# Slot table of a routed expert layer by one-hot matmuls, one expert's bf16 conversion moved, and another order of the first loads

**Profile.** One profiled execution on the slowest core, in us unless ns is written; L12 is line 12 of the kernel. 1 busy time (PEld: TensorE's weight loads), 2 busy tenths in 40 slices (PEclk: granted clock), 3 DMA queues, 4 the chain that ended last, 5 costly groups with the idle time before them and its releaser, 6 DMA issues.

```text
span 2962.1 us, 45151 instructions; the slowest of 8 cores (2892.7 to 2962.1 us)
## 1 busy us (share of the span) xinstructions
PE 2431.6 (82%) x16176; PEld 1291.9 (44%) x16176; DVE 694.6 (23%) x1261; ACT 1002.3 (34%) x1670; POOL 661.8 (22%) x768
## 2 busy tenths in 40 slices
PE   4999997975999969750199999999999999999920
PEld 2433322232433323220166666666666666667610
DVE  4522144453321223260011111111111111111025
ACT  0355566721456557510022122212222122123200
POOL 0001000010010100002533334333333334334200
PEclk9999999997999989875599999999999999999965
DMA  9899999999999999999871532158926123662146
GB/s 177 145 117 108 150 153 151 141 145 157 109 114 128 122 155 158 158 147 118 134 126 23 195 84 43 23 193 288 299 62 226 22 37 77 209 236 56 17 127 220
DMA packets 110180, 396.06 MB, mean 134 GB/s; under 512 B 49920, under 2 KB 50176, under 8 KB 91408
## 3 DMA queue, kind: packets, MB, share of 16 engines
q0 software_dynamic: 86464, 309.03, 61.5%
q1 hardware_dynamic: 23504, 84.14, 9.4%
HBM read 749.22 MB, written 182.27 MB: 314 GB/s over the span
## 4 chain that ended last, share of the span: by engine, by line
PE 71%; DMA 17%; issue 4%; ACT 3%; DVE 3%; POOL 1%; SPq 0%; another core or an unknown queue 0%; ACTq 0%; DVEq 0%; POOLq 0%
PE sc L753 23%; PE fb L769 11%; PE cV L769 5%; PE cS L769 5%; PE cV L677 4%; PE sc L655 4%; DMA x1s<-X 4%; DMA web<-cc_W 4%; PE fb L576 4%; DMA u_rows<-X 3%; PE fb L579 3%; PE fb L582 3%; PE cS L677 3%; PE fb L586 2%; PE sc L661 1%
## 5 line engine op out<-in xcount | busy, mean ns | idle before, releaser
L753 PE MATMUL sc<-XT,W1C 128*128 128x256 bf16 x5888 | 659.2, 274 | 44.6 <-ACT MID L1290 38.0
L1266 ACT ACTIVATE PR<-sc 128x1024 bf16<-128x1024 f32 (+3 forms) x640 | 560.6, 894 | 380.3 <-PE sc L661 228.3
L1290 ACT ACTIVATE MID<-sc,B1V 128x256 bf16<-128x256 f32 x736 | 336.0, 474 | 994.2 <-PE sc L753 977.6
L753 PEld LDWEIGHTS sc<-XT,W1C 128*128 128x128 bf16 x5888 | 576.7, 98 | 128.2 <-issue 53.9
L769 PE MATMUL fb<-W2C,MID 128*128 128x512 bf16 x1472 | 438.0, 379 | 0.0
L441 POOL DMA_DIRECT2D web<-cc_W x224 | 112.4, 502 | 1113.1 <-DMA web<-cc_W 820.9
L655 PE MATMUL sc<-SL,KT 64*128 64x512 bf16 (+3 forms) x1280 | 234.0, 361 | 68.3 <-ACT PR L1266 65.1
L769 PE MATMUL cV<-W2C,MID 128*128 128x512 bf16 x736 | 279.2, 379 | 0.0
L769 PE MATMUL cS<-W2C,MID 128*128 128x512 bf16 x736 | 279.2, 379 | 0.0
L473 POOL DMA_INDIRECT W2C<-web,WIX x176 | 174.3, 990 | 456.4 <-PE fb L769 453.6
L677 PE MATMUL cV<-PR,VT 128*64 128x512 bf16 (+3 forms) x1280 | 242.2, 376 | 11.7 <-DVE SL L1003 11.0
(11 more groups left out here) (132 smaller groups left out, 1636.9 us busy)
## 6 DMA issues: line engine op xcount, KB each, us to landing
web<-cc_W POOLq DMA_DIRECT2D x224, 512.0 KB, 9.8
X<-xcore SPq DMA_DIRECT2D x24, 512.0 KB, 10.9
WS<-wb SPq DMA_DIRECT2D x5, 2048.0 KB, 28.0
x1s<-X SPq DMA_DIRECT2D x16, 512.0 KB, 16.8
W1C<-cc_W POOLq DMA_DIRECT2D x16, 512.0 KB
FX<-x1s SPq DMA_DIRECT2D x16, 512.0 KB, 3.7
W2C<-cc_W POOLq DMA_DIRECT2D x16, 512.0 KB
FU<-u_rows SPq DMA_DIRECT2D x16, 512.0 KB, 4.8
```

Source lines behind the costliest of these rows:

```text
L753: i = t.matmul(out=banks[hc % 4][:, 0:256], lhsT=W1C[c][:, kc * 512 + (hc % 4) * 128:kc * 512 + (hc % 4) * 128 + 128], rhs=XT[v % 2][:, kc ...
L1266: s.activation(out=PR[u % RING][:].rearrange("p (h c) -> p h c", h=2)[:, :, j * 128:512], in_=sc[u % 2][:].rearrange("p (h c) -> p h c", h ...
L1290: s.activation(out=MID[:, hc * 256:(hc + 1) * 256], in_=banks[hc % 4][:, 0:256], func=AF.Gelu, bias=B1V[n % 2][:, hc:hc + 1]).then_inc(s_g ...
```

**Starting point.**

| what | before |
|---|---|
| time of three runs, median | 2955.97 us |
| the profiled execution's own time | 2963.66 us |
| its span on the slowest core, core 3 | 2962.1 us |
| spans of the 8 cores | 2892.7 to 2962.1 us |
| mean granted clock of TensorE | 0.923 to 0.925 of full speed |

**Task.**

```python
# x: (8, 2048, 1024) f32
h = x; x = x + ln(causal_attention_16_heads(ln(h), Wq, Wk, Wv, Wo))         # first layer
y = ln(x)                                                                     # u: the second layer, itself a block
y = y + causal_attention_16_heads(ln1(y), Wq, Wk, Wv, Wp)
flat = ln2(y); logits = flat @ gate_W + gate_b
top_v, top_i = top_k(logits, 2); w = softmax(top_v)
# expert e of 8: gelu(flat @ W1[e] + b1[e]) @ W2[e] + b2[e], W1 1024x4096, W2 4096x1024
y = y + sum over the two chosen experts of w * expert(flat)
x = x + ln(y)
```

**Modification.** Three parts. The slot table is summed on TensorE: VectorE writes one-hot rows of each pair's slot within its tile (AH, 128x4096) and of its tile number (HT, 128x1472), multiplies HT by the token's numbers and by the weight in three bf16 parts (BV), 32 matmuls with 230 columns sum the products over the pairs, and a few VectorE operations turn the sums into META in SBUF; the 32 scatters, the table in HBM and the read are gone. Of the 224 conversions the last 32, those of expert 7, move from before the loads of expert 0 to between the weight loads of the first six visits, six to a visit, with the pace against the attention's units set from 5/2 to 14/5 of a unit a block. At the start GpSimd's queue waits for the first four tiles of x before it issues the first projection weights; W1 of expert 0 is now loaded with a wait for the chunk two before.

```diff
-PACE = [5 * n // 2 for n in range(224)]
+PACE = [14 * n // 5 for n in range(192)]
...
         def pool(g):
+            for tt in range(4):
+                g.wait_ge(d_x[tt], 16)
             g.dma_start(out=wslot(0), in_=wsrc(aW["k"])).then_inc(d_ws[0], 16)
...
-                    if PACE[n] > 0:
+                    if 0 < n < 192:
                         g.wait_ge(t_c, PACE[n])
...
-            convert(0, 224)
+            convert(0, 192)
...
             for c in range(8):
+                if c >= 2:
+                    g.wait_ge(d_w1[c - 2], 32)
                 load_w1(0, c)
-            g.wait_ge(d_meta0, 16)
             g.wait_ge(v_meta, 1)
-            for tt in range(NT):
-                for k in range(2):
-                    n = tt * 2 + k
-                    g.indirect_dma_start(out=meta_h, out_offset=bass.IndirectOffsetOnAxis(ap=SLI[:, 64 + n:65 + n], axis=0),
-                                         in_=MSRC[:, 2 * n:2 * n + 2], in_offset=None).then_inc(d_ms, 16)
             g.wait_ge(v_ix, 1)
-            g.wait_ge(d_meta, 16)
...
                 if v + 2 < NV:
                     gather_x(v + 2)
+                convert(min(224, 192 + 6 * v), min(224, 193 + 6 * v))
                 if v + 1 < NV:
                     load_w1(v + 1, 0)
...
                     for c in range(1, 8):
                         load_w1(v + 1, c)
+                        if c in (2, 4, 6):
+                            convert(min(224, 192 + 6 * v + c // 2), min(224, 193 + 6 * v + c // 2))
                     for c in range(8):
                         load_w2(v + 1, c)
+                        if c in (2, 5):
+                            convert(min(224, 196 + 6 * v + c // 5), min(224, 197 + 6 * v + c // 5))
...
+            t.wait_ge(v_slot, 1)
+            for j in range(32):
+                i = t.matmul(out=banks[2][:, 0:5 * NTL].rearrange("p (w n) -> p w n", n=NTL),
+                             lhsT=AH[j // 16][:, (j % 16) * 128:(j % 16) * 128 + 128],
+                             rhs=BV.rearrange("p (w j n) -> p w j n", j=32, n=NTL)[:, :, j, :], start=(j == 0), stop=(j == 31))
+            i.then_inc(t_tab, 1)
...
+            for sl in range(2):
+                v.wait_ge(d_ust[sl], 16 * 8)
+            v.wait_ge(d_h2, 16 * NT)
+            for k in range(2):
+                mine(v.tensor_tensor(out=AH[k].rearrange("p (j q) -> p j q", q=128),
+                                     in0=SB[:, 16 * k:16 * k + 16].unsqueeze(2).broadcast_to([128, 16, 128]),
+                                     in1=IOB[:, 0:128].unsqueeze(1).broadcast_to([128, 16, 128]), op=OP.is_equal))
+            mine(v.tensor_tensor(out=ht, in0=SB[:, 32:64].unsqueeze(2).broadcast_to([128, 32, NTL]),
+                                 in1=IOB[:, 128:128 + NTL].unsqueeze(1).broadcast_to([128, 32, NTL]), op=OP.is_equal))
...
+            v.tensor_tensor(out=bv5[:, 4], in0=ht, in1=SB[:, 128:160].unsqueeze(2).broadcast_to([128, 32, NTL]), op=OP.mult).then_inc(v_slot, 1)
...
+            v.wait_ge(t_tab, 1)
...
+            v.tensor_tensor(out=metaf[:, :, 1], in0=tab[:, 4], in1=sums, op=OP.add).then_inc(v_meta, 1)
```

More of the change, by code:

```diff
@@ L119, in build_nc @@
     eb2_h = din("L0_ffn_exp_b2", [NE, D])
-    rc_h = din("cc_route", [128, 256])
-    tok_h = din("cc_tok", [128, NT], I32)
-    meta0_h = din("cc_meta", [128, 2 * NTL], I32)
+    rc_h = din("cc_route", [128, 416])
     upper_h = din("cc_upper", [128, 128], BF16)
@@ L132, in build_nc @@
     h2_h = nc.dram_tensor("h2_rows", [T + 128, D], BF16, kind="Internal").ap()
-    meta_h = nc.dram_tensor("slot_meta", [128 * NTL, 2], I32, kind="Internal").ap()
     web_h = nc.dram_tensor("web", [(NE - 1) * 16 * 128, 4096], BF16, kind="Internal").ap()
@@ L192, in build_nc @@
         ONES = sbx("ONES", [128, 128], BF16)
-        RC = sbx("RC", [128, 256], F32)
-        TOK = sbx("TOK", [128, NT], I32)
+        RC = sbx("RC", [128, 416], F32)
         B1A = sbx("B1A", [128, 256], F32)
@@ L202, in build_nc @@
         VOH = sbx("VOH", [128, NV * 8], F32)
-        MSRC = sbx("MSRC", [128, NT * 4], I32)
+        SB = sbx("SB", [128, 192], BF16)
+        IOB = sbx("IOB", [128, 192], BF16)
+        WF = sbx("WF", [128, 64], F32)
         META = sbx("META", [128, 2 * NTL], I32)
@@ L251, in build_nc @@
         METAF = META[:].bitcast(F32)
-        MSRCF = MSRC[:].bitcast(F32)
+        AH = [FX[0][:].bitcast(BF16), FX[1][:].bitcast(BF16)]
+        HT = FU[0][:].bitcast(BF16)[:, 0:32 * NTL]
+        BV = MID[:, 0:5 * 32 * NTL]
         d_const = sem("d_const")
@@ L264, in build_nc @@
         d_route = sem("d_route")
-        d_meta0 = sem("d_meta0")
         d_zero = sem("d_zero")
@@ L270, in build_nc @@
         d_h2 = sem("d_h2")
-        d_ms = sem("d_ms")
-        d_meta = sem("d_meta")
         d_xg = [sem("d_xg0"), sem("d_xg1")]
@@ L292, in build_nc @@
         v_m = sem("v_m")
+        v_slot = sem("v_slot")
         v_meta = sem("v_meta")
@@ L304, in build_nc @@
         t_rank = sem("t_rank")
+        t_tab = sem("t_tab")
         t_xt = sem("t_xt")
@@ L338, in sp @@
             q.dma_start(out=BOB[:], in_=abo_h.partition_broadcast(128)).then_inc(d_bob, 16)
-            q.dma_start(out=meta_h.rearrange("(p t) c -> p (t c)", p=128), in_=meta0_h).then_inc(d_meta0, 16)
             for sl in range(2):
@@ L381, in sp @@
                     q.dma_start(out=RC[:], in_=rc_h).then_inc(d_route, 16)
-                    q.dma_start(out=TOK[:], in_=tok_h).then_inc(d_route, 16)
                     q.dma_start(out=B1A[:], in_=eb1_h).then_inc(d_route, 16)
@@ L396, in sp @@
                     q.dma_start(out=X[sl][:], in_=x1s_r[tt + 2]).then_inc(d_x[sl], 16)
-            q.wait_ge(d_ms, 16 * 2 * NT)
-            q.dma_start(out=META[:], in_=meta_h.rearrange("(p t) c -> p (t c)", p=128)).then_inc(d_meta, 16)
+            q.wait_ge(t_tab, 1)
             for tt in range(NT):
@@ L442, in convert @@
                                 in_=src[r0:r0 + 128, :]).then_inc(d_cv[n % 2], 16)
-            convert(0, 224)
-            last_row = g.to_reg((NE - 1) * 2048 - 1)
+            convert(0, 192)
+            last_rows = [g.to_reg(e * 2048 - 1) for e in range(1, NE)]
             last_expert = g.to_reg(NE - 1)
@@ L461, in load_w1 @@
                 g.wait_ge(t_h, (v - 1) * 32 + 4 * c + 4)
-                g.indirect_dma_start(out=W1C[c][:], out_offset=None, in_=web_h,
+                g.indirect_dma_start(out=W1C[c][:], out_offset=None, in_=web_h[0:min(v, 7) * 2048, :],
                                      in_offset=bass.IndirectOffsetOnAxis(ap=WIX[:, v * 16 + c:v * 16 + c + 1], axis=0),
-                                     bounds_check=last_row, oob_is_err=False).then_inc(d_w1[c], 16)
+                                     bounds_check=last_rows[min(v, 7) - 1], oob_is_err=False).then_inc(d_w1[c], 16)
             def load_w2(v, c):
@@ L472, in load_w2 @@
                 g.wait_ge(t_y, (v - 1) * 8 + c + 1)
-                g.indirect_dma_start(out=W2C[c][:], out_offset=None, in_=web_h,
+                g.indirect_dma_start(out=W2C[c][:], out_offset=None, in_=web_h[0:min(v, 7) * 2048, :],
                                      in_offset=bass.IndirectOffsetOnAxis(ap=WIX[:, v * 16 + 8 + c:v * 16 + 9 + c], axis=0),
-                                     bounds_check=last_row, oob_is_err=False).then_inc(d_w2[c], 16)
+                                     bounds_check=last_rows[min(v, 7) - 1], oob_is_err=False).then_inc(d_w2[c], 16)
             def load_b2(v):
@@ L714, in pe @@
                     pass
-            t.wait_ge(d_route, 64)
+            t.wait_ge(d_route, 48)
             t.wait_ge(v_m, 1)
@@ L728, in transpose_x @@
                 for k in range(2):
-                    if v == 0:
-                        t.wait_ge(v_meta, 1)
-                    else:
+                    if v >= 1:
                         t.wait_ge(s_gelu, (v - 1) * 32 + 29 + k)
@@ L1057, in dve @@
             v.wait_ge(t_c, 2 * N_UNIT)
-            v.wait_ge(d_route, 64)
+            v.wait_ge(d_route, 48)
             mine(v.memset(ONES[:], 1.0))
@@ L1077, in dve @@
             choose(wk2, m2, oh2)
-            mine(v.tensor_tensor(out=cube(MB[:]), in0=oh1, in1=oh2, op=OP.add))
-            v.wait_ge(v_own, own[0])
+            v.tensor_tensor(out=cube(MB[:]), in0=oh1, in1=oh2, op=OP.add).then_inc(v_m, 1)
             v.tensor_tensor(out=gap, in0=m2, in1=m1, op=OP.subtract).then_inc(v_lg, 1)
-            v.wait_ge(v_lg, 1)
-            mine(v.tensor_copy(out=MSRC[:].rearrange("p (t k c) -> p t k c", k=2, c=2)[:, :, 0, 0], in_=TOK[:]))
-            v.tensor_copy(out=MSRC[:].rearrange("p (t k c) -> p t k c", k=2, c=2)[:, :, 1, 0], in_=TOK[:]).then_inc(v_m, 1)
+            mine(v.tensor_copy(out=IOB[:, 0:128], in_=RC[:, 256:384]))
+            mine(v.tensor_copy(out=IOB[:, 128:128 + NTL], in_=RC[:, 196:196 + NTL]))
+            mine(v.tensor_copy(out=SB[:, 160:192], in_=RC[:, 384:416]))
```

(61 more changed lines are left out.)

**Effect.** The edit saved 3.5% of the run time.

The changed kernel takes 2853.7 us in the profiled run. The ratio is 0.9654, with a 95% interval of 0.9635 to 0.9673: 102 us less.

What follows compares the result with a forecast made beforehand. The prediction took TensorE to bound the kernel nearly everywhere, except while idle for 146.1 us between routing and the first visit. Its terms: 2956 - 108 - 18 - 8 + 8 = 2830 us, range 2798 to 2868.

Steps and rivals of the forecast that it cites:

- "108 us less" between routing and the first visit: TensorE's idle time of 146.1 us between routing and the first visit: first transposes start near 1361 us, 108 us less.
- "18 us" for shorter waits in the second attention's end: Later stores and loads in the second attention: chain waits of 18.7 and 9.8 us shorten by perhaps 18 us together.
- "8 us" at the start: Start of the kernel: x loaded ahead of the weights comes about 10 us earlier, counted as 8 us saved.
- "8 us" for the conversions in the visits: First visits: 32 blocks of conversion there cost 8 us, as only visits also loading a new expert run short.
- The strongest opposite way: First six visits: queued conversions return 147 us as idle TensorE, time 2970 us; chance within 2% 0.05, slower 0.01.

**Why the prediction was right, and where its terms were off.**

It forecast 2830 us, in a range of 2798 to 2868 us, and faster by over 2%; 2854 us was measured. The direction, the place and the main mechanism held. The cause of the gain is the order of transfers ahead of the expert layer: with expert 7's conversions in front, the load of expert 0's 32 MB of f32 could not begin before 1388 us, though the second attention had ended 114 us earlier, and the gathers of the first visit stood behind both. Moved away, the first visit starts 117 us earlier. With the conversions moved and the old scatters kept, the kernel took 0.9758 of its time, 71 us less; with the new table and the conversions left in front it took 0.9953, 14 us less (4 to 24); with both, 102 us less.

- "108 us less" between routing and the first visit: on the profiled core 104.3 us were measured (from 1327.7 to 1468.7 us before, from 1314.6 to 1351.3 us after, the difference of the two stretches). Its parts were right in size: VectorE's large operations took 14.4 us against 15 estimated, TensorE's 32 matmuls ended 6 us after them against 9. What it left out is a wait of 7.2 us of VectorE for the last store of normalised rows, which the change makes it wait for before it writes the one-hot rows; that store took 25.9 us beside the loads of W1.
- The forecast gave one sum for the moved conversions and the new table, and no split. The runs show that they do not simply add. The table alone brings 14 us: TensorE then still idles for 82 us, because the gathered rows follow 16 MB of W1 in one queue and TensorE has them 53 us after their issue. What was in the way was the volume of transfers ahead, more than the time to issue them.
- "18 us" for shorter waits in the second attention's end: right in size. On the profiled core the second attention's first scores begin 4.0 us later than before and its last ones 14.5 us earlier, 18.5 us in all; in the mean of the eight cores it is 20 us. The forecast named two waits of the chain, 18.7 and 9.8 us, and left out the longest, 44.3 us for a store. Behind the last scores 1.4 us were lost, with the transfer engines at 0.99 under the loads of W1.
- "8 us" at the start: the mis-sized term. The row behind it, 17.1 us, names the load of the gate's bias, not x; that VectorE really waited for x is seen after the change, where its first work and TensorE's first transposes come 10.0 us earlier, as forecast. But TensorE then waits 7.2 us for the key weights, which were issued only at 12.9 us and took 25.1 us; the first projections end 3.1 us earlier, and at the start of the second attention nothing is left of it (4.0 us later on this core, 1.4 us earlier in the mean of eight, whose starts differ by up to 19 us). With the weights first again, on one chip, the time is 0.9667 of before against 0.9687 with x first, and the four cores of the chip's quicker die, whose mean varies less, are 1.4 us quicker with the weights first; 8 us the other way would show there (standard deviation between runs under 4 us, six runs each).
- "8 us" for the conversions in the visits: behind the first visit's start the profiled core took 7.4 us more, and a core of the slower die measured with and without the late conversions 11.9 us. That the size fits is luck, for the mechanism was another one. It was above all the second visit that ran short, which has the same expert as the first: 69.6 us instead of 60.5. Only the sixth, 65.6 us instead of 58.9, follows the loads of a new expert, as the forecast had it. The forecast took the room for the conversions from a stretch with the transfer engines at 0.16; in the first visit before, where they begin, the share was 0.94, with W2 of expert 0. So the third late conversion stopped the in-order queue for 37.9 us. The delayed weights still came in time on this core; TensorE waited for ScalarE's activations, which began up to 11 us late while the queue worked off its backlog. Why they were late stays open. From 1430 to 1440 us, after TensorE's short waits there, its granted clock was 0.51, which is its lower level of 1.2 GHz; eight matmuls took 1.87 us there and 1.03 us a moment before. By the Trainium skill, TensorE: Matmul & The Clock Gate, section Part 1: The HAM clock gate, the throttled state is the default and activity releases it; the trace agrees, with 0.51 here and 0.50 in a stretch of 40 us in which TensorE was idle (1410 to 1450 us, the table alone).
- The strongest opposite way, all 147 us of the moved conversions coming back as idle TensorE, needed transfer engines without room. Over these six visits they were at 0.42 of their time before and at 0.72 after. Without the late conversions the kernel stands at 0.9617, against 0.9654 to 0.9701 in the four ratios with them, x or the weights first, so some 11 to 25 us came back on the slowest core, and 1 us in the mean of the quicker die; the slowest core's time spreads as much from run to run.

In the sum, 110 us on the profiled core are 104.3 from routing to the visits and 13.1 ahead of it, less 7.4 behind; the forecast had 108, 26 and 8. Of the 24 us between 2830 and 2854 us, 16 are these differences, 13 of them ahead of routing, and of those 12 the start. The other 8 are in the profiled run of the kernel before, 7.7 us above its median of 2956 us. The split is that of one core: in the mean of the eight cores the slots come 21.4 us earlier and the stretch to the first visit shrinks by 89.8 us, 111.2 us together. Before, all cores began their first visit between 1456 and 1470 us, behind the conversions, though their slots were ready between 1328 and 1348 us, those of the profiled core first of all.

**What to carry to other kernels.**

When an engine idles for long, ask of the transfers in front of it not only which instruction was issued late, but how many bytes lie ahead of the one that is awaited, in its own queue; taking away issue time in front of a full queue mostly moves the wait (the table alone brought 14 us). Work whose result is needed last belongs behind the transfers that are needed first, into a stretch where the transfer engines have room; but a wait in an in-order queue for an earlier background transfer holds up everything behind it (37.9 us here). Letting the first such transfer come only after a large foreground load has passed should avoid that; no run tried it. Look also at what an idle engine really waited for: the queue had stopped, but TensorE's waits ended at ScalarE. A first load put ahead of another gains only up to the point where the other one becomes the wait.

**What the runs showed of the hardware.**

A gather of 512 KB in two halves, issued from GpSimd's queue behind 16 MB of casting loads of the same queue, was there 53 us after the first issue (1397.4 to 1450.8 us), and in the changed kernel, with the loads of W1 done, after 6 us (1344.9 to 1351.3 us). By the Trainium skill, DMA: Bandwidth & Descriptors, section Queues, rings and completion order, a DMA engine takes turns between queue rows, and each row has a ring of its own on every engine; that the gather waited for its own queue's bytes fits this. That another row is served meanwhile is seen in the stores of normalised rows, issued from SyncE, which got through beside such loads in 25.9 us for 256 KB, the median of five.

One-hot rows by a broadcast compare in bf16 ran at 2.25 us for 2,048 columns (two in 4.50 us), and the products of two bf16 operands, one broadcast, at 1.68 us for 1,472; the product with a per-partition scalar took 0.60 us for the same 1,472 columns:

```profile
1328.36 0.60 DVE L1143 TENSOR_SCALAR MID<-FU,RC 128x1472 bf16<-128x1472 bf16 x1
...
1329.27 1.68 DVE L1147 TENSOR_TENSOR MID<-FU,SB 128x1472 bf16<-128x1472 bf16 x1
```

The Trainium skill, VectorE: DVE Perf Modes, section The perf-mode tier table, gives 1,224 ns for a tensor_tensor of 2,048 bf16 elements from SBUF; with an operand broadcast along the inner dimension, as here, this trace does not show that mode: its 2.25 us are near the 2,293 ns that the same row gives for fp32.

The two dies differ on each of the three chips, at a like mean clock (0.925 and 0.924 in the kernel before): a visit takes 56.5 us on a core of the quicker die and mostly 57 to 61 us on one of the slower die. In the kernel before, the 23 visits took 61 us longer on core 3 than on core 5, and TensorE waited for ScalarE's activations 38.0 us in all on core 3 and not at all on core 5; why ScalarE is late on one die stays open. The slower die paid most for the background transfers, but not alone: core 7 of the changed kernel, of the quicker die, took 351.2 us for its first six visits where its neighbours took 344 to 345, and core 0 of the run with the scatters kept 363.9 us.
